# Gated delta rule: decays and betas made inside the delta stage, and the last merge of the inverse in 32x32 blocks

**Profiler page.** How to read it: one execution, slowest core, us unless ns; L and a number is a source line. 1 busy time by engine, 2 the same in 40 slices (tenths; PEclk the granted TensorE clock), 3 DMA queues, 4 the chain that set the end, 5 groups by cost and what they waited for, 6 DMA issues and landing times. The chain is left out here.

```text
span 3039.3 us, 69951 instructions
## 1 busy us (share of the span) xinstructions
PE 2648.5 (87%) x30022; PEld 1883.1 (62%) x30022; DVE 1913.8 (63%) x2943; ACT 984.7 (32%) x2055; POOL 917.2 (30%) x746
## 2 busy tenths in 40 slices
PE   4789954899999999999999999999877966978998
PEld 2545521667776777677767776677745645765664
DVE  2512225787888788878887888876449334346733
ACT  2221113334443435343434344332010610114631
POOL 0222201434443444444343434342001400002420
PEclk7879976999999999999999999999988956898999
DMA  1323001000000000010000100000112002321001
GB/s 46 63 80 96 0 8 44 19 2 26 26 23 16 26 26 23 5 37 26 23 13 19 37 23 18 14 19 9 28 63 43 2 5 80 94 76 51 1 8 40
DMA packets 49810, 95.52 MB, mean 31 GB/s; under 512 B 10403, under 2 KB 30381, under 8 KB 48822
## 3 DMA queue, kind: packets, MB, share of 16 engines
q1 hardware_dynamic: 47046, 83.73, 9.4%
q0 software_dynamic: 1840, 6.29, 0.8%
q10 hardware_dynamic: 640, 1.32, 0.2%
HBM read 83.55 MB, written 7.77 MB: 30 GB/s over the span
## 5 line engine op out<-in xcount | busy, mean ns | idle before, releaser
L2121 PE MATMUL delta_side<-xnT,delta_w 128*128 128x512 f32 x512 | 258.1, 629 | 9.6 <-DMA delta_cw<-in_l_conv 7.6
L2604 DVE SCALAR_TENSOR_TENSOR delta_conv<-delta_pad,delta_cw,delta_conv 128x1024 f32<-128x1024 f32 x144 | 233.8, 1624 | 0.8
L2040 POOL TENSOR_TENSOR delta_decn<-delta_dec,delta_sbeta 128x512 f32<-128x512 f32 x32 | 49.2, 1539 | 501.4 <-ACT delta_dec L2471 501.4
L422 PE MATMUL f_gu<-xnT,f_w 128*128 128x512 f32 (+1 forms) x368 | 172.8, 614 | 26.9 <-DVE f_hid L491 13.8
L2057 POOL TENSOR_TENSOR delta_kqg<-delta_kkq,delta_eg 128x512 f32<-128x512 f32 x96 | 164.1, 1738 | 0.0
L2414 ACT ACTIVATE delta_pad<-delta_side 128x512 f32<-128x512 f32 x128 | 76.3, 597 | 255.8 <-PE delta_side L2121 255.8
L481 DVE SCALAR_TENSOR_TENSOR f_sig<-f_sig,f_gu 128x512 f32<-128x512 f32 (+1 forms) x46 | 31.6, 687 | 198.9 <-ACT f_sig L449 198.9
L2079 POOL TENSOR_TENSOR delta_conv<-delta_conv,delta_sig 128x1024 f32<-128x1024 f32 x32 | 79.2, 2475 | 239.1 <-ACT delta_sig L2428 239.1
L2121 PEld LDWEIGHTS delta_side<-xnT,delta_w 128*128 128x128 f32 x512 | 89.7, 194 | 93.0 <-issue 85.1
L422 PEld LDWEIGHTS f_gu<-xnT,f_w 128*128 128x128 f32 (+1 forms) x368 | 67.1, 190 | 113.6 <-issue 99.0
L2325 PE MATMUL delta_side<-delta_wo,delta_y 128*128 128x256 f32 x512 | 122.2, 388 | 3.0 <-DVE x L2712 3.0
(11 more groups left out here) (432 smaller groups left out, 6487.0 us busy)
## 6 DMA issues: line engine op xcount, KB each, us to landing
delta_eg<-decay_rows SPq DMA_DIRECT2D x64, 192.0 KB, 3.4
mix_w<-in_l_w SPq DMA_DIRECT2D x16, 768.0 KB, 4.9
delta_w<-in_l_win SPq DMA_DIRECT2D x16, 512.0 KB, 3.8
mix_w<-in_l_w SPq DMA_DIRECT2D x16, 384.0 KB, 5.5
delta_wz<-in_l_win SPq DMA_DIRECT2D x16, 256.0 KB, 4.1
delta_wo<-in_l_wout SPq DMA_DIRECT2D x16, 256.0 KB, 2.6
f_weight<-combine_rows_d POOLq DMA_DIRECT2D x5, 512.0 KB, 34.4
q_rows<-p_out SPq DMA_DIRECT2D x4, 512.0 KB, 2.6
```

Of the source, the lines that this page charges most:

```text
L422: ins = pe.matmul(gu[s % 2][0:n, g, :], w[:, j, k, g, 0:n], C.xnT[:, k, h * 512:(h + 1) * 512], start=(k == 0), stop=(k == KD - 1))
L2121: ins = pe.matmul(side[:, h, :], w[:, k, f, :], C.xnT[:, k, half(h)], start=(k == 0), stop=(k == KD - 1))
L2604: ins = dve.scalar_tensor_tensor(out=a, in0=p[:, :, tap:tap + SEQ], scalar=cw[:, f, tap:tap + 1], in1=a, op0=ALU.mult, op1=ALU.add)
```

**Timings so far.**

| | before |
|---|---|
| median of 3 runs | 3028.78 us (3021.71 to 3031.63) |
| the profiled execution | 3040.98 us, span 3039.3 us |
| granted TensorE clock, mean | 0.926 |
| busy share of the span | TensorE 87%, VectorE 63%, ScalarE 32%, GpSimd 30% |

**Computes.**

```python
beta = jax.nn.sigmoid(hidden_states @ W_b.T)
a = (hidden_states @ W_a.T).astype(jnp.float32)
g = -jnp.exp(A_log.astype(jnp.float32)) * jax.nn.softplus(a + dt_bias)
...
g = jnp.cumsum(g.reshape(Bb, H, NC, chunk), axis=-1)
diff = g[..., :, None] - g[..., None, :]
decay = jnp.tril(jnp.exp(jnp.tril(diff)))
A = -jnp.tril(kb @ jnp.swapaxes(k, -1, -2) * decay, -1)
I = jnp.eye(chunk, dtype=jnp.float32)
T = solve_triangular(I - A, jnp.broadcast_to(I, A.shape), lower=True)
u = T @ vb
w = T @ (kb * jnp.exp(g)[..., None])
...
def step(S, inp):
    q_i, k_i, u_i, w_i, g_i, dm_i = inp
    attn = q_i @ jnp.swapaxes(k_i, -1, -2) * dm_i
    v_new = u_i - w_i @ S
    out = q_i * jnp.exp(g_i)[..., None] @ S + attn @ v_new
    g_last = g_i[..., -1:]
    k_dec = k_i * jnp.exp(g_last - g_i)[..., None]
    S = S * jnp.exp(g_last)[..., None] + jnp.einsum('bhck,bhcv->bhkv', k_dec, v_new)
    return (S, out)
```

**Patch.** The decay stage is gone. Its operations stand in the delta stage, in buffers that the chunks use later (vv, kd, inv, N, core, and the PSUM of ring, gain and value): the projection ahead of head 0's projections, the turn, the series and the sums at places in step n = -1, each engine's in its fixed order. In the series, each pair of a multiply and an add becomes one operation. In the last merge of the inverse, a product of full 64x64 blocks with a masked matrix becomes a product of the 32x32 blocks that aren't zero, and only the upper right block of X is written; the mask m64 and GpSimd's masked copy B64 are gone.

```diff
-KH, VH, CK = 16, 32, 64
+KH, VH, CK, CB = 16, 32, 64, 32
...
-def decay_stage(nc, C, w_ba, dt_bias, a_log, ba_d, eg_d):
...
@@ delta_stage, buffers
+        early = vv[:, :, :, :].rearrange("p c b n -> p (c b n)")
+        wba = early[:, 0:2 * KD * VH].rearrange("p (k v) -> p k v", k=KD)
...
+        ba = inv[:, :, :, :].rearrange("p c b n -> p (c b n)")[0:2 * VH, :]
+        rows = N[:, :, :, :].rearrange("p s b n -> p (s b n)").rearrange("p (x a n) -> p x a n", x=2, a=2)
+        eg_rows = core[1][:, 0, 0:2, :]
...
+        def block_rows(h, k):
+            return slice(h * CK + k * CB, h * CK + (k + 1) * CB)
+        def narrow(bank):
+            return ring[:, bank, 0:256].rearrange("p (s b n) -> p s b n", s=2, b=B)
...
@@ sync
+            sp.dma_start(wba, w_ba).then_inc(ba_loaded, 16)
+            load_weights(0)
+            for t, src in ((dt, dt_bias), (al, a_log)):
+                for h in range(2):
+                    sp.dma_start(t[head_rows(h), :], src[h:h + 1, :].broadcast_to([CK, KH])).then_inc(rates_loaded, 16)
             sp.dma_start(nw[:, :], norm_w).then_inc(consts, 16)
-            load_weights(0)
+            sp.wait_ge(ba_taken, 1)
+            sp.dma_start(ba_d, ba).then_inc(ba_stored, 16)
+            sp.wait_ge(ba_stored, 16)
+            for a in range(2):
+                src = ba_d[a * VH:(a + 1) * VH, :].rearrange("(k h) (r j) -> k r h j", h=2, j=CK)
+                for k in range(KH):
+                    sp.dma_start(rows[(k % 8) * BC:(k % 8 + 1) * BC, k // 8, a, :].rearrange("r (h j) -> r h j", h=2),
+                                 src[k]).then_inc(reloaded, 16)
+            sp.wait_ge(eg_ready, 1)
+            sp.dma_start(eg_d.rearrange("(a r) n -> r a n", a=2), eg_rows).then_inc(eg_stored, 16)
+            sp.wait_ge(eg_stored, 16)
             load_decays(0)
...
@@ gpsimd, start_inverse
-                    pool.tensor_tensor(B32[:, :, :, :], NT_[:, :, :, :], mask(m32), ALU.mult)
-                    B_made.inc(pool.tensor_tensor(B64[:, :, :, :], NT_[:, :, :, :], mask(m64), ALU.mult))
+                    B_made.inc(pool.tensor_tensor(B32[:, :, :, :], NT_[:, :, :, :], mask(m32), ALU.mult))
...
@@ tensor
+            pe.wait_ge(ba_loaded, 16)
+            for h in range(2):
+                for k in range(KD):
+                    ins = pe.matmul(bap[:, h, :], wba[:, k, :], C.xnT[:, k, half(h)], start=(k == 0), stop=(k == KD - 1))
+            ins.then_inc(ba_ready, 1)
             pe.wait_ge(masks_set, MASKS)
+            def turn_rows():
+                pe.wait_ge(reloaded, 16 * 2 * KH)
+                for a in range(2):
+                    for x in range(2):
+                        ins = pe.transpose(cols[:, a, x * P:(x + 1) * P], rows[:, x, a, :], C.ident)
+                ins.then_inc(cols_ready, 1)
+            def sum_decays():
+                pe.wait_ge(got, 2)
+                pe.wait_ge(halves_cut, 2)
+                for i, m in enumerate((C.upper, C.lower, halves[:, 0, :], halves[:, 1, :])):
+                    ins = pe.matmul(sums[:, i, :], m, C.g[:, :], start=True, stop=True)
+                ins.then_inc(sums_ready, 1)
+            def turn_decays():
+                pe.wait_ge(exps_ready, 3)
+                for x in range(2):
+                    ins = pe.transpose(egp[:, x, :], egc[:, x * P:(x + 1) * P], C.ident)
+                ins.then_inc(eg_turned, 1)
...
+            def couple(X):
+                for s in range(2):
+                    for b in range(B):
+                        for h in range(2):
+                            up, low = block_rows(h, 0), block_rows(h, 1)
+                            pe.matmul(narrow(0)[up, s, b, :], NT_[low, s, b, 0:CB], X[low, s, b, CB:CK], start=True, stop=True)
+                            ins = pe.matmul(narrow(1)[up, s, b, :], X[up, s, b, 0:CB], ident[up, 0:CB], start=True, stop=True)
+                return ins
+            def upper_right():
+                for s in range(2):
+                    for b in range(B):
+                        for h in range(2):
+                            up = block_rows(h, 0)
+                            ins = pe.matmul(narrow(0)[up, s, b, :], XT[up, s, b, 0:CB], Y[up, s, b, 0:CB], start=True, stop=True)
                 return ins
...
-                if r in (6, 8):
-                    if r == 6:
-                        B_made.wait(pe, n, pair + 1)
-                    dve("X5" if r == 6 else "X7")
-                    product(0, B32 if r == 6 else B64, X)
+                if r == 6:
+                    B_made.wait(pe, n, pair + 1)
+                    dve("X5")
+                    product(0, B32, X)
                     ins = product(1, X, None)
-                if r in (7, 9):
-                    act("Y6" if r == 7 else "Y8")
-                    dve("XT6" if r == 7 else "XT8")
+                if r == 7:
+                    act("Y6")
+                    dve("XT6")
                     ins = product(0, XT, Y)
+                if r == 8:
+                    act("NT")
+                    dve("X7")
+                    ins = couple(X)
+                if r == 9:
+                    act("Y8")
+                    dve("XT8")
+                    ins = upper_right()
...
@@ tensor's order in step n = -1, second pair (each under `if n < 0`)
+                        turn_rows()      # ahead of invert_round(n, 1, 0)
+                        sum_decays()     # ahead of sum_squares(n + 1, 1, 0)
+                        turn_decays()    # behind sum_squares(n + 1, 1, 1)
...
@@ scalar, invert_round
+                if event == "Y8":
+                    ins = act.activation(Y[:, :, :, 0:CB], narrow(0), ACT.Copy)
...
@@ vector
+            def ask():
+                dve.wait_ge(rates_loaded, 64)
+                dve.wait_ge(cols_ready, 1)
+                ch.link(dve.tensor_tensor(split(z), split(cols[:, 1, :]), by_head(dt), ALU.add))
+                dve.scalar_tensor_tensor(out=e, in0=z, scalar=-1.0, in1=z, op0=ALU.mult, op1=ALU.min).then_inc(asked, 1)
+            def ratio():
+                dve.wait_ge(e_ready, 3)
+                ch.link(dve.tensor_scalar(s, e, 2.0, None, ALU.add))
+                ch.link(dve.reciprocal(s, s))
+                ch.link(dve.tensor_tensor(s, s, e, ALU.mult))
+                ch.link(dve.tensor_tensor(s2, s, s, ALU.mult))
+                ch.link(dve.tensor_scalar(po, s2, 2.0 / 19, None, ALU.mult))
+            def powers(first, last):
+                for i in range(first, last, -2):
+                    ch.link(dve.scalar_tensor_tensor(out=po, in0=po, scalar=2.0 / i, in1=s2, op0=ALU.add, op1=ALU.mult))
+            def decay_rates():
+                ch.link(dve.scalar_tensor_tensor(out=po, in0=po, scalar=2.0, in1=s, op0=ALU.add, op1=ALU.mult))
+                ch.link(dve.scalar_tensor_tensor(out=z, in0=z, scalar=0.0, in1=po, op0=ALU.max, op1=ALU.add))
+                ch.link(dve.tensor_scalar(z, z, -1.0, None, ALU.mult))
+                dve.tensor_tensor(split(C.g[:, :]), split(z), by_head(al), ALU.mult).then_inc(got, 1)
+                ch.link(dve.tensor_scalar(C.beta[:, :], C.beta[:, :], 1.0, None, ALU.add))
+                ch.link(dve.reciprocal(C.beta[:, :], C.beta[:, :]))
+                dve.tensor_scalar(C.nbeta[:, :], C.beta[:, :], -1.0, None, ALU.mult).then_inc(got, 1)
...
-                if event in ("X3", "X4", "X5", "X7", "X9"):
+                if event in ("X3", "X4", "X5", "X7"):
                     ins = dve.tensor_tensor(X, X, by_chunk(ring[:, bank, :]), ALU.add)
...
+                if event == "XT8":
+                    ins = dve.tensor_copy(XT[:, :, :, 0:CB], narrow(bank))
+                if event == "X9":
+                    for h in range(2):
+                        up = block_rows(h, 0)
+                        ins = dve.tensor_copy(X[up, :, :, CB:CK], narrow(bank)[up, :, :, :])
...
@@ vector's order in step n = -1, second pair
+                        ask()               # ahead of start_pair(n, 1)
+                        ratio()             # behind gate(n + 1, 2)
                     convolve(n + 1, 3, 2)
+                        powers(17, 11)
                     convolve(n + 1, 3, 1)
+                        powers(11, 1)
                     convolve(n + 1, 3, 0)
+                        decay_rates()
                     gate(n + 1, 3)
```

More of the change, by code:

```diff
@@ L1832, with delta_stage @@
      "weighted", "summed", "added"))}
-def delta_stage(nc, C, w_in, conv_w, norm_w, w_out, eg_d, router_w, router_b, combine):
+def delta_stage(nc, C, w_in, conv_w, norm_w, w_out, w_ba, dt_bias, a_log, ba_d, eg_d, router_w, router_b, combine):
     with Stage(nc, "delta") as st:
@@ L1864, in delta_stage @@
         attnT, inv = (st.sb(n, [P, NC, B, CK]) for n in ("attnT", "inv"))
-        gu, sbeta, dec, decn, N, PP, PT, XT, B32, B64 = (
-            st.sb(n, [P, 2, B, CK]) for n in ("gu", "sbeta", "dec", "decn", "N", "PP", "PT", "XT", "B32", "B64"))
+        gu, sbeta, dec, decn, N, PP, PT, XT, B32 = (
```

(83 more changed lines are left out.)

**After the run.** The kernel now needs 1.5% less time.

The changed kernel took 2983.27 us (median of 4 runs, 2972.0 to 2989.55); the kernel before took 3030.2 us beside it (median of 4). The ratio is 0.9847, with a 95% interval of 0.981 to 0.9884: about 47 us faster, of which the two parts of the change made very unequal shares.

The account below looks back on a forecast made before the run. A serial chain, no engine, bounds the delta rule's start; TensorE bounds steady heads. The move saves 51 - 12 - 1.5 - 7, some 30 us, the merge 13 us: 2985 us, range 2945 to 3008.

Parts of the forecast that it names:

- The earlier start of the projections: Start of the delta rule: the first projection needs only its own weights and eight more matmuls, starting near 432.5, 51 us earlier.
- What the decays' VectorE work costs head 0: Head 0's VectorE chain: the decays' work, 13.6 us less eight merged operations, adds about 12 us with gaps.
- sums and exponentials: Start of the delta rule: the decays' sums and exponentials add 1.5 us.
- The new wait for head 1's weights: TensorE waits about 7 us, as the next head's weights are issued behind the store and reload of the decays.
- The merge: Inverse's last merge: 48 matmuls per pair of chunks at quarter size save 0.4 us per pair, 13 us over 32 pairs.
- the bad case: Merge: 32x32 products lose the overlap between two heads, 50 ns an instruction, 64 us in all, ending at 3062 us.
- these two smaller operations: Merge's last step: VectorE's two smaller operations against one change little.

**Why the prediction was right in its total, and wrong in its terms.**

I forecast 2985 us, and 2983.27 was measured. The main cause is the one named: the decays are no longer made in a stage of their own ahead of the delta rule. The part from the issue of the decay weights' load to the first matmul of the next stage, the layer part, is 45.6 us shorter in the changed kernel (1683.56 instead of 1729.19 us), and 38.9 us shorter with this move alone (1690.27). The changed kernel's own trace says the same: when head 1's first projection starts, ahead of the first use of the new merge, it stands at 70.79 instead of 109.58 us behind that load, 38.8 us earlier. Of the rest, 1.4 us come up to head 3, 0.3 in the steady heads and 5.2 behind the start of the last head; of these 5.2, 1.7 are the layer's last 32 matmul instructions, which are the same in both kernels and met a higher granted clock (1.00 instead of 0.81):

```profile
533.81 2.92 PE L2121 MATMUL delta_side<-xnT,delta_w 128*128 128x512 f32 x4
...
2140.20 8.80 PE L2325 MATMUL delta_side<-delta_wo,delta_y 128*128 128x256 f32 x32
```

```profile
2098.03 7.14 PE L2302 MATMUL delta_side<-delta_wo,delta_y 128*128 128x256 f32 x32 [0.27 <-issue]
```

That the total came out within 2 us is partly luck. I forecast some 30 us for the move and 13 for the merge; the move brought about 39 and the merge about 4.5.

- **The earlier start of the projections: right.** I took 51 us, since the first projection no longer waits for the decays; the first projection starts 7.43 us behind the decay weights' load instead of 59.18, so 51.75.
- **What the decays' VectorE work costs head 0: too large.** I added all of its 12 us, and 1.5 us for sums and exponentials, to head 0's chain. From the first projection to head 0's first products of keys it took 46.83 us before (483.41 to 530.24) and 51.35 after (433.56 to 484.91), so 4.5 us more, not 13.5. Head 0's VectorE chain wasn't full. Before, it stood for 1.12 us ahead of the last gate and 2.53 us ahead of the first normalization, waiting for ScalarE; after, both start with no wait, since the decays' operations fill that time. In VectorE's timeline, before and then after:

```profile
517.49 1.23 DVE L2616 SCALAR_TENSOR_TENSOR delta_conv<-delta_sig,delta_conv 128x1024 f32<-128x1024 f32 x1 [1.12 <-ACT delta_sig L2439]
521.25 1.23 DVE L2631 TENSOR_TENSOR delta_kkq<-delta_conv,delta_sig 128x1024 f32<-128x1024 f32 x1 [2.53 <-ACT delta_sig L2460]
```

```profile
474.25 1.22 DVE L2655 SCALAR_TENSOR_TENSOR delta_conv<-delta_sig,delta_conv 128x1024 f32<-128x1024 f32 x1
475.38 2.08 DVE L2670 TENSOR_TENSOR delta_kkq<-delta_conv,delta_sig 128x1024 f32<-128x1024 f32 x1
```

  Another 2.3 us come from TensorE's clock: VectorE begins 4.54 instead of 6.84 us behind the first projection. Three operations of one convolution took 5.88 instead of 7.24 us; before, GpSimd multiplied two decay matrices beside them (504.29 to 508.32), which after come later (from 474.42). That this made the difference isn't shown. And the sums and exponentials run beside the chain: VectorE's last wait in it is 5.03 us, where it was 5.35. The step that failed is that work added to a chain was counted in full, without a look at the chain's waits. The windows of TensorE at the first projections (us, busy, granted clock, DMA share, GB/s) show the clock, before and then after; 0.50 is the level of 1.2 GHz and 1.00 that of 2.4:

```profile
476.00:483.40 7.40, 0.00 (x0) 0.63 0.44 115
483.40:487.80 4.40, 4.39 (x5) 0.50 0.96 294
487.80:496.50 8.70, 8.48 (x20) 0.98 0.19 73
```

```profile
428.40:433.50 5.10, 5.09 (x8) 0.69 0.31 96
433.50:437.00 3.50, 3.50 (x9) 1.00 0.35 74
437.00:444.20 7.20, 7.13 (x17) 1.00 0.07 15
```

  Before, TensorE did nothing from 476.00 to 483.40 and began the projections at 1.2 GHz; after, it had worked on the decays' own projection just ahead (428.40 to 433.50), and every projection of head 0 in these rows ran at 2.4 GHz.

- **The new wait for head 1's weights: right in kind, small in size.** I took 7 us, since that load is now issued behind the store and reload of the decays; TensorE waited for 9.39 us, and for 9.22 to 10.75 us in the traces of three other kernels with the move. With the load issued ahead of the wait for the decays, that wait was gone and the layer part 10.2 us shorter, so this cost is shown.
- **The merge: wrong in the mechanism twice.** I held the 29 ns that I read for an instruction of the 64x64 products (their rows give 31) to be near what any instruction costs, and so counted 0.4 us per pair of chunks. But the first two 32x32 products of the merge take 0.68 us for 64 instructions, 10.6 ns each, and the last 0.63 us for 32, 20 ns each; 50 ns, which I priced as the bad case, showed in no row. TensorE saves 1.33 + 0.45 us per pair; its busy time falls by 3.37 us per head, 54 us over 16 heads. Then I took TensorE's saving for the kernel's, since TensorE was busy 96.9 of 100.1 us. A steady head stayed at 100.05 us (100.06 before); the merge alone, on the kernel before, gave 100.03. The changed kernel's layer part is 6.7 us shorter than with the move alone, 3.3 of it in head 0 and 3.2 at the end, where the pipeline fills and empties. In head 0, though, 1.4 us are a shorter wait for head 1's weights (9.39 instead of 10.75 us) and 0.9 a higher granted clock right behind it (0.67 instead of 0.54), both ahead of the first merge, so that some 4.5 us are left for the merge.

**Where TensorE's 3.4 us per head went.** A steady head is a chain that changes hands between TensorE and VectorE, and the waits that TensorE has left in the trace all end on VectorE. The places of the same operations within a head, counted from its first inverse, before and after, give the account:

| within a head | gain (-) or loss (+), us |
|---|---|
| a small VectorE sum of the router (128x8 elements) waits for GpSimd, 0.91 instead of 0.17 us | +0.74 |
| first pair: smaller copy of X transposed | -0.26 |
| first pair: last step of the merge in two VectorE operations | +0.28 |
| gates of z, second pair | +0.12 |
| second pair: the merge's products arrive earlier | -1.18 |
| second pair: last step of the merge in two operations | +0.27 |

The sum is -0.03 us. With the merge alone, on the kernel before, the same places moved by the same amounts within 0.04 us. In the first pair the merge stands where VectorE has work without a gap, so that TensorE's shorter products only lengthen its waits. In the second pair 1.18 us reach the chain, and what VectorE lost elsewhere takes them back. Two of these losses are shown by runs: with a spare GpSimd operation in the place of the one that the change removed, the small sum took 0.17 us, the head 99.31 us and the layer part 10.7 us less; with the last step of the merge also written by one VectorE operation instead of two (a version that overwrites blocks of X that must stay, and is read for its time alone), the head took 98.63 us. I had held these two smaller operations to change little. The -0.26 and +0.12 are read from the traces only.

The Trainium skill, "SBUF — State Buffer", section "SBUF: two separate sides", says that VectorE and GpSimd share a pair of ports under an exclusive lock, held for a whole instruction, which a VectorE operation with two SBUF inputs needs when the GpSimd operation reads SBUF too. The traces agree: the sum of two 128x8 operands in SBUF ended with the GpSimd operation that ran beside it, at 0.91 us and at 0.70 us instead of 0.17, while the one-input reduction just ahead of it took 1.08 us in both kernels, beside GpSimd too.

What stays open: the layer's gain of 45.6 us and the 47 us of the medians agree, but 7.8 us of the profiled spans' difference lie behind the layer part in code that is the same, and weren't traced to a cause. The split of the 45.6 us rests on one trace of each kernel, and is uncertain by the two microseconds or so by which the weights' wait and the granted clock differ between them. Nor was a kernel tried that does both repairs, the weights' early load and GpSimd's other order.

**What to carry to other kernels.**

A stage of small, dependent steps ahead of a pipeline's first turn can run inside that turn; count its cost there by the waits it can fill, and look at every load that is now queued behind its stores. An engine that is busy 97% of a stage isn't therefore its bound: if its remaining waits all end on another engine, work taken from it can turn into waits, so follow one turn operation by operation before pricing a saving. And removing an operation from an engine with time to spare shifts when its other operations run, which can cost the critical engine more than the operation did.

**What was not expected of the hardware.**

- 32x32 float32 products ran at 10.6 ns per instruction start to start where neighbours take four different groups of rows (64 in 0.68 us), at 20 ns where they take two (32 in 0.63 us), and 64x64 products in two such groups at 31 ns (64 in 2.01 us), all at the full clock of 2.4 GHz. The Trainium skill, "TensorE: Matmul & The Clock Gate", section "Wait — 56ns, not 53.3ns?", gives about 25 ns as a floor from one small matmul to the next; the measured 10.6 ns is well below it, so for products in different tiles of the array the measurement decides. Its section "Part 3: Packing small matmuls — row/col tiling" says that matmuls at different tile positions overlap, with which these rows agree.
- A VectorE operation on 32 partitions takes as long as on 128: 0.42 us for 256 elements per partition in both forms of the merge's last step, so two operations on quarters cost twice what one on all would.
